# A graph kernel whose relational rows carry their scores along in the gather

### Which function is being tuned?

```python
for r in range(N_REL):                                   # 3
    h = (x @ W[r]).reshape(N, HEADS, HEAD_DIM)           # 4 heads of 32
    a_s = jnp.einsum('nhc,hc->nh', h, att_src[r])
    a_d = jnp.einsum('nhc,hc->nh', h, att_dst[r])
    score = jax.nn.leaky_relu(a_s[src] + a_d[dst], NEG_SLOPE)
    score = jnp.where(mask[:, None], score, NEG)         # edges of this relation, and every node itself
    smax = jax.ops.segment_max(score, dst, num_segments=N)
    ex = jnp.exp(score - smax[dst])
    denom = jax.ops.segment_sum(ex, dst, num_segments=N)
    alpha = ex / denom[dst]
    msg = alpha[:, :, None] * h[src]
    rel_out = jax.ops.segment_sum(msg, dst, num_segments=N).reshape(N, HEADS * HEAD_DIM)
    out = out + weights[r] * (rel_out + bias[r])
```

### What was edited?

The rows of `rel_h_table` grow from 128 to 132 columns: three more stores put the four source scores of each node and relation behind its row. The groups of the upper half (56 to 111) are gathered first, all of them beside the score stage, and SyncE copies the last four columns of each gathered row from the ring straight into the scores. In the score stage TensorE looks up the source scores for the lower 28 steps only. For the upper 28 steps only the destination side is left, whose masks VectorE makes there in place of ScalarE. `L1_SPLIT` becomes 56, 15, 3, 15, 3 groups (before 84, 14, 3, 11, 0), which leaves 20 groups (before none) to be gathered in `row_pass`. `row_pass` takes the groups in the order of the gathers. The core of the diff:

```diff
+LOOKED_UP = 28
+ROW = F + HEADS
-L1_SPLIT = (84, 14, 3, 11, 0)
+L1_SPLIT = (56, 15, 3, 15, 3)
...
-        rel_h_table = dram("rel_h_table", (NREL * NP, F))
-        row_spill = dram("row_spill", (NB // GB, P, GB * F))
+        rel_h_table = dram("rel_h_table", (NREL * NP, ROW))
+        row_spill = dram("row_spill", (NB // GB, P, GB * ROW))
...
+        first_scored = LOOKED_UP * 2
+        orders = [[*range(first_scored, GROUPS), *range(first_scored)], [*range(GROUPS)], [*range(GROUPS)]]
...
-                    sp.dma_start(row_spill[n], ring[:, j].rearrange("p u f -> p (u f)")).then_inc(spilled[j], 16)
+                    sp.dma_start(row_spill[n][:, 0:GB * w], ring[:, j].rearrange("p u f -> p (u f)")).then_inc(spilled[j], 16)
+                    if p == 0 and n >= first_scored:
+                        sp.dma_start(scores[:, n * GB:(n + 1) * GB, :], ring[:, j, :, F:ROW]).then_inc(spilled[j], 16)
+                if scores is not None:
+                    for k in range(first + count - DEPTH, first + count):
+                        sp.wait_ge(spilled[k % DEPTH], slot_done[p, k])
...
+            looked_up = LOOKED_UP if typed else STEPS
...
                     def load(n):
                         if n >= 3:
-                            act.wait_ge(other_mask, n - 2)
+                            act.wait_ge(other_mask, min(n - 2, looked_up))
+                            if n - 3 < looked_up:
+                                act.wait_ge(own_mask, n - 2)
+                            else:
+                                act.wait_ge(own_made, n - 2 - looked_up)
...
                     for n in range(STEPS):
-                        act.wait_ge(row_loaded[n % 3], 16 * (n // 3 + 1))
-                        act.activation(square, row16[:, n % 3, own_k, :], ACT.Square, bias=minus_part[:, 0:1])
+                        if n < looked_up:
+                            act.wait_ge(row_loaded[n % 3], 16 * (n // 3 + 1))
+                            act.activation(square, row16[:, n % 3, own_k, :], ACT.Square, bias=minus_part[:, 0:1])
...
-                        pe.wait_ge(other_mask, n + 1)
...
-                        pe.wait_ge(own_mask, n + 1)
+                        if n < looked_up:
+                            pe.wait_ge(other_mask, n + 1)
...
+                        if n < looked_up:
+                            pe.wait_ge(own_mask, n + 1)
+                        else:
+                            pe.wait_ge(own_made, n + 1 - looked_up)
...
+                    def own_masks(n):
+                        dve.wait_ge(row_loaded[n % 3], 16 * (n // 3 + 1))
+                        dve.wait_ge(own_res, n - 1)
+                        dve.tensor_scalar(om[:, n % 2, :], row16[:, n % 3, own_k, :], iota_part[:, 0:1], None, ALU.is_equal)
+                        dve.drain().then_inc(own_made, 1)
                     masks(0)
                     for n in range(STEPS):
-                        if n + 1 < STEPS:
+                        if n + 1 < looked_up:
                             masks(n + 1)
-                        select(n)
+                        if n < looked_up:
+                            select(n)
+                        elif n < STEPS:
+                            own_masks(n)
...
-        rel_stores = [(tiles(rel_h_table[rows[r], :]), relh[:, :, r * F:(r + 1) * F]) for r in range(NREL)]
+        rel_stores = [(tiles(rel_h_table[rows[r], 0:F]), relh[:, :, r * F:(r + 1) * F]) for r in range(NREL)]
+        rel_stores += [(tiles(rel_h_table[rows[r], F:ROW]), node_a[:, :, 4 * r:4 * r + 4]) for r in range(NREL)]
```

More of the change, by code:

```diff
@@ L75, in build @@
         X = sb("X", [P, T, F])
-        sizes = {"hidf": T * HID, "bigf": (IB + 1) * T, "ringf": RING * HID, "ebuf": NB * 12, "em": SL * 12}
+        sizes = {"hidf": T * HID, "bigf": (IB + 1) * T, "ringf": DEPTH * GB * ROW, "ebuf": NB * 12, "em": SL * 12}
         starts = dict(zip(sizes, itertools.accumulate(sizes.values(), initial=0)))
@@ L124, in build, with ring_of, rows_back_of @@
         XR = hidf[:, T * F:2 * T * F].rearrange("p (t f) -> p t f", t=T)
-        ring = ringf.rearrange("p (j u f) -> p j u f", j=DEPTH, u=GB)
-        rows_back = bigf[:, 6000:6000 + DEPTH * GB * F].rearrange("p (j u f) -> p j u f", j=DEPTH, u=GB)
+        def ring_of(w):
+            return ringf[:, 0:DEPTH * GB * w].rearrange("p (j u f) -> p j u f", j=DEPTH, u=GB)
+        def rows_back_of(w):
+            return bigf[:, 6000:6000 + DEPTH * GB * w].rearrange("p (j u f) -> p j u f", j=DEPTH, u=GB)
         ebuf_i = ebuf[:, :, :].rearrange("p a b -> p (a b)").bitcast(i32)
@@ L162, in build @@
         passes = {"gathers": 0, "stores": 0}
+        first_scored = LOOKED_UP * 2
+        orders = [[*range(first_scored, GROUPS), *range(first_scored)], [*range(GROUPS)], [*range(GROUPS)]]
+        slot_free, slot_done, slot_count = {}, {}, [0] * DEPTH
+        for p, order in enumerate(orders):
+            for k, n in enumerate(order):
+                slot_free[p, k] = slot_count[k % DEPTH]
+                slot_count[k % DEPTH] += 32 if p == 0 and n >= first_scored else 16
+                slot_done[p, k] = slot_count[k % DEPTH]
         def stage(*names):
@@ L632, in _, with gather_background @@
                     mm.then_inc(turned, 1)
-        def gather_background(block, table, index, first, count, store=(), terms=(), own=()):
-            base, stores = passes["gathers"] * (GROUPS // DEPTH), passes["stores"]
+        def gather_background(block, table, index, first, count, store=(), terms=(), own=(), scores=None):
+            p, stores, w = passes["gathers"], passes["stores"], table.shape[1]
+            order, ring, base = orders[p], ring_of(w), p * (GROUPS // DEPTH)
             if first == 0:
@@ L644, in _ @@
                     pool.wait_ge(table_stored, stores + 16 * len(store))
[L645 to L648, removed]
+                for k in range(first, first + count):
+                    n, j = order[k], k % DEPTH
+                    if slot_free[p, k]:
+                        pool.wait_ge(spilled[j], slot_free[p, k])
                     for u in range(GB):
@@ L663, in _ @@
                         sp.dma_start(dst, src).then_inc(table_stored, 16)
-                for n in range(first, first + count):
-                    j, m = n % DEPTH, base + n // DEPTH
-                    sp.wait_ge(gathered[j], 16 * GB * (m + 1))
-                    sp.dma_start(row_spill[n], ring[:, j].rearrange("p u f -> p (u f)")).then_inc(spilled[j], 16)
+                for k in range(first, first + count):
+                    n, j = order[k], k % DEPTH
+                    sp.wait_ge(gathered[j], 16 * GB * (base + k // DEPTH + 1))
+                    sp.dma_start(row_spill[n][:, 0:GB * w], ring[:, j].rearrange("p u f -> p (u f)")).then_inc(spilled[j], 16)
[4 more added lines that the diff above has]
+                        sp.wait_ge(spilled[k % DEPTH], slot_done[p, k])
                 if own:
@@ L699, in score_fetch @@
         def score_fetch(own, own_raw, others, other_dest, ahead, own_dest=None):
-            (st, block, (row0, row1, row2, own_mask, own_res, own_taken, other_mask, other_res, other_taken, parts_ready)) = stage(
-                "row_loaded0", "row_loaded1", "row_loaded2", "own_mask", "own_result", "own_taken", "other_mask", "other_result",
+            (st, block, (row0, row1, row2, own_mask, own_made, own_res, own_taken, other_mask, other_res, other_taken, parts_ready)) = stage(
+                "row_loaded0", "row_loaded1", "row_loaded2", "own_mask", "own_made", "own_result", "own_taken", "other_mask", "other_result",
                 "other_taken", "parts_ready")
@@ L747, in _ @@
                     for n in range(STEPS):
-                        act.wait_ge(row_loaded[n % 3], 16 * (n // 3 + 1))
-                        act.activation(square, row16[:, n % 3, own_k, :], ACT.Square, bias=minus_part[:, 0:1])
[L750 to L754, removed]
+                        if n < looked_up:
+                            act.wait_ge(row_loaded[n % 3], 16 * (n // 3 + 1))
+                            act.activation(square, row16[:, n % 3, own_k, :], ACT.Square, bias=minus_part[:, 0:1])
+                            act.drain()
+                            if n >= 2:
+                                act.wait_ge(own_res, n - 1)
+                            act.activation(om[:, n % 2, :], square, ACT.Relu, bias=ones[:, 0:1], scale=-1.0)
+                            act.drain().then_inc(own_mask, 1)
                         if n + 2 < STEPS:
@@ L767, in _ @@
                             t = block_tiles(pe, "D", n // 2)
-                        pe.wait_ge(other_mask, n + 1)
[L769 to L777, removed]
-                        pe.wait_ge(own_mask, n + 1)
+                        if n < looked_up:
+                            pe.wait_ge(other_mask, n + 1)
+                            if n >= 2:
+                                pe.wait_ge(other_taken, n - 1)
```

(37 more changed lines are left out.)

### What did one profiled run look like?

How to read it: one execution, slowest core, us unless ns; L and a number is a source line. 1 busy time by engine, 2 the same in 40 slices (tenths; PEclk the granted TensorE clock), 3 DMA queues, 4 the chain that set the end, 5 groups by cost and what they waited for, 6 DMA issues and landing times. The chain is left out here.

```text
span 5643.1 us, 68316 instructions
## 1 busy us (share of the span) xinstructions
PE 3196.0 (57%) x21570; PEld 2171.2 (38%) x21571; DVE 3105.3 (55%) x3912; ACT 1259.6 (22%) x1216; POOL 1916.5 (34%) x1826
## 2 busy tenths in 40 slices
PE   1143427778787849959388910734546526365262
PEld 1133323333335424444277810622226525255152
DVE  5822216656566142141355488869966667366673
ACT  2421110100015322212133311014425400054000
POOL 0077760000000000000077765300007777367774
PEclk9955558989899979979788855976775568555595
DMA  0000010000008414304166623712108647487374
GB/s 18 1 2 2 2 26 26 23 23 29 23 29 262 163 39 148 120 1 146 42 176 168 172 83 71 217 34 71 60 20 223 184 125 227 84 221 192 117 232 99
DMA packets 296619, 550.29 MB, mean 98 GB/s; under 512 B 57227, under 2 KB 119621, under 8 KB 295717
## 3 DMA queue, kind: packets, MB, share of 16 engines
q10 hardware_dynamic: 136144, 202.18, 13.3%
q1 hardware_dynamic: 102324, 255.71, 12.8%
q0 software_dynamic: 57920, 89.35, 7.9%
HBM read 400.61 MB, written 146.45 MB: 97 GB/s over the span
## 5 line engine op out<-in xcount | busy, mean ns | idle before, releaser
L651 POOL DMA_INDIRECT arena<-row_table,idx_Dsrc x896 | 935.8, 1044 | 1042.4 <-DMA row_table<-arena 722.6
L651 POOL DMA_INDIRECT arena<-rel_h_table,idx_DsrcT x448 | 497.7, 1111 | 2115.7 <-DMA rel_h_table<-arena 1951.7
L1241 PE MATMUL ps<-arena 128*128 128x512 bf16 (+1 forms) x3136 | 677.4, 378 | 162.8 <-issue 88.7
L775 PE MATMUL ps<-arena 128*128 128x100 bf16 x6720 | 492.1, 256 | 247.3 <-DVEq L804 233.7
L1215 DVE TENSOR_SCALAR arena<-arena,src_of 128x3200 bf16<-128x3200 int16 x448 | 441.4, 1049 | 328.8 <-PE ps L1241 324.8
L904 PE MATMUL ps<-rhsf,onehot 128*128 128x128 f32 x2688 | 420.4, 307 | 271.7 <-DVEq L889 265.1
L775 PEld LDWEIGHTS ps<-arena 128*128 128x128 bf16 x6720 | 461.4, 126 | 259.7 <-DVEq L804 243.2
L522 POOL DMA_INDIRECT edges_by_dst<-recst,posidx x416 | 421.7, 1014 | 401.2 <-DVEq L467 270.6
L1241 PEld LDWEIGHTS ps<-arena 128*128 128x128 bf16 x3136 | 298.0, 102 | 542.4 <-issue 273.4
L904 PEld LDWEIGHTS ps<-rhsf,onehot 128*128 128x128 f32 x2688 | 360.8, 209 | 333.5 <-issue 330.1
L1398 PE MATMUL ps<-arena 128*128 128x512 f32 (+1 forms) x1050 | 410.4, 554 | 75.3 <-ACTq L1387 70.5
(11 more groups left out here) (314 smaller groups left out, 4874.1 us busy)
## 6 DMA issues: line engine op xcount, KB each, us to landing
arena<-lo_rows ACTq DMA_DIRECT2D x168, 512.0 KB, 6.5
row_spill<-arena SPq DMA_DIRECT2D x336, 256.0 KB, 4.1
arena<-row_spill ACTq DMA_DIRECT2D x336, 256.0 KB, 3.8
arena<-turned_counts SPq DMA_DIRECT2D x100, 800.0 KB, 4.5
arena<-running_counts SPq DMA_DIRECT2D x50, 800.0 KB, 6.6
running_counts<-arena SPq DMA_DIRECT2D x25, 800.0 KB
turned_counts<-arena ACTq DMA_DIRECT2D x12, 1600.0 KB, 11.6
arena<-row_table,idx_Dsrc POOLq DMA_INDIRECT x896
```

Source lines behind the costliest of these rows:

```text
L651: pool.indirect_dma_start(ring[:, j, u, :], None, table, bass.IndirectOffsetOnAxis(index[:, b:b + 1], 0)).then_inc(gathered[j], 16)
L775: mm = pe.matmul(o, xm_r[r][:, z, u * P:(u + 1) * P], other3[r][:, k], start=r == 0 and k == 0, stop=r == R - 1 and k == 2)
L1241: mm = pe.matmul(psf[:, a:a + n], dst_hot[:, z, :], src_hot[:, z, a:a + n], start=False, stop=True, skip_group_check=True)
```

### How long did it take before?

| | |
|---|---|
| time, median of 3 runs | 5640.48 us (5635.85 to 5645.58) |
| profiled execution, its own time | 5645.29 us |
| its span | 5643.1 us |
| busy share of the span, PE / PEld / DVE / ACT / POOL | 57% / 38% / 55% / 22% / 34% |
| mean granted TensorE clock, as a share of 2.4 GHz | 0.746 |
| gathers of `rel_h_table` | 448, 1111 ns each, 497.7 us busy |
| loads of `lo_rows` | 168, 512 KB each, 6.5 us from issue to landing (median) |
| writes of `row_spill` | 336, 256 KB each, 4.1 us from issue to landing (median) |

### What was predicted before the run?

The prediction took TensorE to bound the score stage, with GpSimd's gathers beside it. The stage saves about 105 us, costs elsewhere take 25 us, so -80 us: 5560 us, range 5525 to 5605 us.

### Did it help?

Faster: a run takes 0.69% less time than it did.

| | before | after |
|---|---|---|
| time, median | 5638.16 us | 5600.09 us |
| ratio after / before, 95% interval | | 0.9931 (0.9914 to 0.9948) |
| profiled execution, its own time / span | 5645.29 / 5643.1 us | 5596.74 / 5595.0 us |
| source lookup matmuls, whole kernel | 6720 | 4704 |
| mean granted clock of TensorE, share of 2.4 GHz | 0.746 | 0.735 |

The kernel became 0.7% faster, 38 us, where 80 us were forecast (78 us from the median here). The two medians of before (5640.48 ahead of the prediction, 5638.16 here) differ by one more run.

What follows compares the result with a forecast made beforehand.

Steps and rivals of the forecast that it cites:

- TensorE bounds the stage, with the gathers running beside it for as long: Score stage: TensorE busy 46.15 of 50 us, 40 gathers of 1.25 us beside it on GpSimd.
- The 430 us that the forecast gave the stage: Score stage before the change: 84 groups of four gathers are 420 us; 56 lookup steps come to about 7.6 us each.
- The lower 28 steps stay at 213 us: Score stage, lower half: source lookups remain, so 28 steps at 7.6 us stay at 213 us.
- The upper 28 steps take 108 us: Score stage, upper half: 3.5 us a step, 98 us, plus 10 us for choosing the first half of the destination scores.
- The table store costs 10 us more: Table store, 18.9 us from issue to first gather: issuing 9600 more small pieces may take another 10 us.
- The segment maximum costs 5 us more: Segment maximum: gathers run at 1.9 us each, so four more push its end by about 5 us.
- the stretch from the segment sum to the row pass 10 us: Between the sum's last gather and row pass: 28 more gathers take 53 us against 45 us idle, 10 us too many.
- The 20 late groups and the node terms fit under the row pass's 175 us: Row pass on GpSimd: 20 groups (100 us) and node terms (60 us) fit under its 175 us.

### Why the direction was right and the gain half of what was forecast

The main cause of the gain is that the change takes load from both engines that bounded the score stage at once. It removes 2016 source matmuls from TensorE and 112 gathers from GpSimd, and the stage fell from 448.5 to 368.4 us. (With the source matmuls went VectorE's masks and selections for them; no run parts the two, but before the change TensorE was busy 46.15 of 50 us there and VectorE 24.83.) Neither half does that alone: with the source lookups cut but 84 groups of gathers left beside the stage, as before, it took 450.9 us and the kernel was 0.26% slower than before; with the gathers shared out the new way and all lookups kept it took 446.9 us and the kernel was 0.48% slower. Of the 80 us, 38 us were left in the measured time: a longer table store, segment sum and row pass took most of the rest (15, 10 and 11 us in the profile).

The prediction, point by point:

- **TensorE bounds the stage, with the gathers running beside it for as long.** Right, and the second half of the sentence weighs as much as the first, as the two runs just named show. The 430 us that the forecast gave the stage are its lookups (426 us in the profile); 9 us of preparing and 14 us of choosing stand around them, before and after, and cancel.
- **The lower 28 steps stay at 213 us.** Right: about 211 us, from TensorE's first lookup at 2840.8 us to the first step of the upper half at 3052.0.
- **The upper 28 steps take 108 us: 3.5 us a step, and 10 us of choosing destination scores.** Too short, and the largest failing step: they took 134 us (3052.0 to 3186.4), and the stage saved 80 us in place of 105. Two terms were off. An undisturbed step takes 3.95 us: TensorE was granted half its clock throughout these steps (0.50 to 0.51, 1.2 GHz), so that 24 matmuls took 3.3 us where the forecast took 2.6, the mean of a stretch granted 0.82; and a gap of 1.2 us comes with every second step. Over 28 steps that is 28 x 0.45 = 13 us. The other 13 us are waits for index loads. The gathers now take the upper half of the edges first, which brings the blocks of pure padding at the end of the list to the end of these 56 groups; their gathers all read row 0 at up to 0.74 us a packet, and the index loads wait behind them. With the padding spread over different rows those waits fell from 37.2 to 3.0 us and the stage by 13.3 us; with the copies of the four score columns left out they stayed, at 42.4 us. That the forecast saw the DMA engines as a limit was right; it was the rows that the gathers read, not the rate of the loads.
- **The table store costs 10 us more.** It cost 15.0 us in the profile of the change, and 18 in four other runs with the same stores. The forecast took the queue's issue for the price. With the narrow stores issued from another queue the first gather still started 33.2 us after the first issue (33.9 in the changed kernel, 18.9 before), so most of it is the time of the 9600 pieces of 16 bytes on the DMA engines: some 12 us at 13 GB/s after the wide rows had passed. The Trainium skill, "DMA: Bandwidth & Descriptors", section "Specifications", states that pieces under 512 bytes fall off the line rate, since the engine then reads, changes and writes back. The trace agrees in direction: 154 KB in such pieces added 15 us, while 4.9 MB in pieces of 512 bytes took 18.6.
- **The segment maximum costs 5 us more, and the stretch from the segment sum to the row pass 10 us.** The maximum cost 1.5 us, less than forecast; the second 10.7, as forecast.
- **The 20 late groups and the node terms fit under the row pass's 175 us.** Wrong: GpSimd now ended the row pass, which took 190.0 us, 11 more than before. The forecast added 80 gathers at 1.25 us and 50 at 1.2 us to 160 us. The 130 took 183 us, 1.4 us each, beside a VectorE at work and DMA engines busy 0.89 of the time, and 7 us passed from the end of the last gather to the next stage. With 25 of them left out the row pass took 172.5 us and VectorE ended it.

The sum of these misses, 25 + 5 + 11 - 4 = 37 us, is about what separates the 80 us forecast from the 42 us that the stages show in the two profiles. So the mechanism held and the direction was no luck; the sizes of the upper steps, the store and the row pass were each taken too small.

What was not tried: the granted clock of the upper half was read, not changed, so what full clock would give back there is not shown. Nor was it opened why gathers of one row are slow; that the same gathers from different rows are fast is shown.

### What carries over to other kernels?

When two engines run side by side for the same length of time, price a change on both: taking work from one of them alone returned nothing here (448.5 us became 450.9 and 446.9), and each half of this change made the kernel slower by itself. Where work moves from a stage with no slack into later stages, take the pace of that engine from the later stages' own rows and add up its whole queue there, tail included. An order of work that is harmless in one stage (padding last) may meet a load that someone waits for in another.

### What did the runs show of the hardware that was not expected?

- Stretches with many gathers in which all 128 rows are the same row took three to five times as long per packet on the DMA engines as ordinary ones (0.48 and 0.74 us against 0.13 and 0.15), and the index loads, on another queue, waited behind them (37.2 us, 3.0 us with different rows).
- 9600 writes of 16 bytes to device memory held the sixteen DMA engines for some 12 us at 13 GB/s after the wide rows had passed, and the store grew by 15.0 us; 9600 writes of 512 bytes, 32 times the bytes, took 18.6 us in all before the change.
- TensorE, busy 39.19 of 50 us in the run with the padding spread, was granted 0.50 of its clock (1.2 GHz) in that stretch, while before the change it was busy 46.15 of 50 us at 0.83:

```profile
3100.00:3150.00 50.00, 39.19 (x288) 29.86 (x287) 5.87 (x12) 3.99 (x12) 24.71 (x26) 0.50 0.86 214
```
